# Split and one-hot work moved between VectorE, ScalarE and GpSimd in a four-stage cross-attention and expert kernel

**Profile.** How to read it: one execution, slowest core, us unless ns; L and a number is a source line. 1 busy time by engine, 2 the same in 40 slices (tenths; PEclk the granted TensorE clock), 3 DMA queues, 4 the chain that set the end, 5 groups by cost and what they waited for, 6 DMA issues and landing times.

```text
span 1072.6 us, 14393 instructions
## 1 busy us (share of the span) xinstructions
PE 681.3 (64%) x4061; PEld 420.9 (39%) x4061; DVE 666.6 (62%) x1746; ACT 305.5 (28%) x695; POOL 428.8 (40%) x379
## 2 busy tenths in 40 slices
PE   4639679569567620488889647575774111599992
PEld 2214334224223310367774223233342111487882
DVE  1738899999997966444446524455462777543444
ACT  1012232222222312144444214242432001144440
POOL 2302222327217167700005596876510470366551
PEclk9969799789798855699996578797885555599997
DMA  7476454536365314133332100000002500011114
GB/s 203 172 227 197 148 199 148 185 128 221 102 220 178 109 35 117 56 97 110 111 85 59 28 17 25 23 22 20 11 1 68 187 0 0 23 40 43 43 36 131
DMA packets 83594, 102.55 MB, mean 96 GB/s; under 512 B 11288, under 2 KB 66014, under 8 KB 83295
## 3 DMA queue, kind: packets, MB, share of 16 engines
q1 hardware_dynamic: 61566, 80.76, 23.7%
q0 software_dynamic: 6592, 13.51, 4.5%
q10 hardware_dynamic: 15360, 7.34, 2.4%
HBM read 81.92 MB, written 19.66 MB: 95 GB/s over the span
## 4 chain that ended last, share of the span: by engine, by line
DVE 35%; PE 34%; POOL 12%; issue 10%; DMA 5%; ACT 2%; SPq 1%; DVEq 0%; POOLq 0%; ACTq 0%
DVE oh L1074 4%; DMA oh<-index 4%; PE PS L1826 3%; DVE ctok L1064 3%; PE PS L1804 3%; POOL yb L581 3%; PE PS L1809 3%; POOL xs L549 2%; PE PS L1634 2%; DVE oh L1073 2%; POOL qhi L604 2%; DVE pk L1087 2%; PE PS L1817 2%; DVE pkr L1037 2%; PE PS L1594 2%
## 5 line engine op out<-in xcount | busy, mean ns | idle before, releaser
L581 POOL DMA_INDIRECT yb<-ys,yrow x64 | 63.3, 989 | 144.8 <-DMA ys<-y 120.0
L549 POOL DMA_INDIRECT xs<-xn,row x64 | 74.8, 1169 | 47.9 <-DVE row L1034 29.8
L1529 PE MATMUL PS<-ident,gs 128*128 128x128 f32 x320 | 57.7, 308 | 54.9 <-ACT vv L723 54.9
L715 ACT COPY gs<-PS 128x512 f32<-128x512 f32 x80 | 46.9, 586 | 113.7 <-PE PS L1520 103.7
L1515 PE MATMUL PS<-oh,T 128*128 128x512 bf16 x240 | 74.8, 425 | 4.9 <-DVE oh L1073 4.9
L1520 PE MATMUL PS<-oh,T 128*32 128x512 bf16 x960 | 75.8, 425 | 0.3 <-issue 0.3
L544 POOL TENSOR_TENSOR vv<-vv,coef 128x1280 f32<-128x1280 f32 x16 | 38.7, 2417 | 92.4 <-DVE coef L1057 92.0
L1529 PEld LDWEIGHTS PS<-ident,gs 128*128 128x128 f32 x320 | 37.6, 154 | 94.7 <-issue 90.9
L1204 DVE TENSOR_REDUCE nmx<-PS 128x4 f32<-128x616 f32 x64 | 48.8, 794 | 40.3 <-PE PS L1675 40.0
L723 ACT COPY vv<-PS 128x256 f32<-128x256 f32 x80 | 30.0, 375 | 140.1 <-DVE pk L1087 133.4
L1074 DVE TENSOR_SCALAR oh<-oh,pcol 128x2048 bf16<-128x2048 bf16 x80 | 69.4, 867 | 0.0
(11 more groups left out here) (361 smaller groups left out, 1844.8 us busy)
## 6 DMA issues: line engine op xcount, KB each, us to landing
oh<-index SPq DMA_DIRECT2D x80, 512.0 KB
oh<-index SPq DMA_DIRECT2D x80, 128.0 KB
x<-xs SPq DMA_DIRECT2D x96, 64.0 KB, 1.9
ys<-y ACTq DMA_DIRECT2D x48, 128.0 KB, 2.1
w0r<-in_w SPq DMA_DIRECT2D x1, 3072.0 KB, 14.1
xs<-nil SPq DMA_DIRECT2D x1, 2048.0 KB
wg1r<-in_wg SPq DMA_DIRECT2D x8, 256.0 KB, 5.8
wu1r<-in_wu SPq DMA_DIRECT2D x8, 256.0 KB, 5.9
```

Source lines behind the costliest of these rows:

```text
L549: pool.indirect_dma_start(xs[:], bass.IndirectOffsetOnAxis(ap=row0[:, QT * b + t, k:k + 1], axis=0), xn1[:, b % 2, t, :], None).then_inc(s ...
L581: pool.indirect_dma_start(yb[:, b % 2, t, k, :], None, ys[:], bass.IndirectOffsetOnAxis(ap=yrow0[:, QT * b + t, k:k + 1], axis=0))\
L715: act.copy(gs[:, g % 2, :], PS[:, 5 + g % 2, :]).then_inc(s["g_ev"], 1)
L1529: last = pe.transpose(PS[:, PT_BANK[m % 2], t * P:(t + 1) * P], gs[:, m % 2, t * P:(t + 1) * P], ident[:])
```

**Starting point.**

| what | value |
|---|---|
| median of 3 runs | 1067.35 us (1061.83 to 1072.75) |
| the profiled execution's own time | 1074.42 us |
| its span | 1072.6 us |
| busy: TensorE, VectorE, ScalarE, GpSimd | 681.3, 666.6, 305.5, 428.8 us |
| sampling, stretch 120 to 180 us: TensorE, VectorE, ScalarE, GpSimd busy | 52.15, 56.65, 18.05, 14.81 us of 60; DMA share 0.62 |
| sampling, stretch 300 to 360 us, the same | 40.85, 53.28, 16.76, 25.77 us of 60; DMA share 0.65 |
| attention, stretch 642 to 692 us, the same | 30.97, 22.95, 18.34, 37.24 us of 50 |
| ScalarE's copy of 128x512 samples (L715), x80 | 586 ns each |
| ScalarE's copy that makes `w0h` (L739), at 422.3 us | 5312 ns |
| VectorE's subtraction that makes `w0l` (L1138), at 427.6 us | 6559 ns |
| the three passes that make the result rows (L1133, L1134, L1135), from 413.9 us | 2291, 2291, 2286 ns |
| first product with `w0h` on TensorE | at 443.9 us |
| wait of the first sampling step for `oh` from DMA | 21.06 us from 45.56 us |

**Reference program.**

```python
x = x + deformable_attention(ctx, ctx, layernorm(x), mask)   # L0 attention, x is 4 x 512 x 128
x = x + experts_top4_of_32(layernorm(x))                     # L0 ffn
x = x + attention(layernorm(x), ctx, ctx)                    # L1 attention, 16 heads, 154 keys
x = x + experts_top2_of_8(layernorm(x))                      # L1 ffn, 20 Sinkhorn rounds

# deformable attention: per query, head and point (NK = 5), two neighbouring rows are sampled
x0 = jnp.floor(ix); dx = ix - x0; i0 = x0.astype(int32); i1 = i0 + 1
sk = 0.5 * ((1 - dx) * gather(Kh, i0) + dx * gather(Kh, i1))
sv = 0.5 * ((1 - dx) * gather(Vh, i0) + dx * gather(Vh, i1))
attn = softmax(einsum('bhqd,bhqkd->bhqk', Qh / sqrt(HD), sk))
ctx = einsum('bhqk,bhqkd->bhqd', attn, sv)

# L0 experts
topk_ids = top_k(sigmoid(x @ gate_w.T) + e_bias, 4)
out = sum over the four experts of combine * ((silu(x @ w1) * (x @ w3)) @ w2)
```

**Change tried.** The tail of the one-hot matrix is made on ScalarE by two activations (absolute value of the difference, then 1 minus it, cut off at 0) instead of one comparison on VectorE. The sampled values `vv` and the weights `coef` are laid out so that the ten summands that `combine` adds lie side by side; ScalarE writes `vv` at a stride for that. The parts of `post` lie in new slots, the last in slot 24 instead of 27, and in two of them the operation that another engine waits for comes first. The weights of the first experts are loaded ahead of the first index store; `w0h` is made in 8 pieces on ScalarE during the sampling, from step 44 on, and `w0l` in 4 pieces on VectorE in parts 10 and 15 of the last batch's `post`. The result rows are made in six pieces between tile pairs 16 and 26. The query split of the L1 attention, two operations on GpSimd, is one operation on VectorE, and GpSimd's gathers begin at slot -26 instead of -22 and its additions at -16 instead of -14.

```diff
@@ -39,7 +39,10 @@
 SCATTER_FIRST = 24
-POST_LAST = SCATTER_FIRST + QT - 1
+POST_SLOTS = {9: [9], 10: [10], 11: [11], 12: [13], 13: [14], 14: [15], 15: [16], 16: [17], 17: [19], 18: [20], 19: [21, 22],
+              20: [23], 21: [24], 22: [25], 23: [26], 24: [27]}
+POST_LAST = max(POST_SLOTS)
+HIGH_FIRST, HIGH_PIECES, LOW_PIECES = 44, 8, 4
 SLOTS_OH = 4
@@ -67,7 +70,7 @@
 MAX_FIRST = -4
-GATHER_FIRST, ADD_FIRST = -22, -14
+GATHER_FIRST, ADD_FIRST = -26, -16
 Q_SLOTS = {-7: 0, -5: 1, -4: 2, -2: 3}
@@ -224,11 +227,11 @@
         pk = ssb("pk", [P, NK, 2, QT * GH, HD])
-        vv = ssb("vv", [P, 3, NK, 2, QT * GH, HD])
+        vv = ssb("vv", [P, 3, QT * GH, HD, NK, 2])
         pkr = ssb("pkr", [P, NK, 2, QT * GH])
         ee = ssb("ee", [P, NK, QT * GH])
-        coef = ssb("coef", [P, 2, NK, 2, QT * GH])
+        coef = ssb("coef", [P, 2, QT * GH, NK, 2])
         sm = ssb("sm", [P, 3, QT * GH])
@@ -386,6 +389,10 @@
 
+        def piece(n, pieces):
+            width = E0 * 2 * I0 // pieces
+            return slice(n * width, (n + 1) * width)
+
         def steps():
@@ -395,7 +402,7 @@
             preps = [(b + 1, n)] if b + 1 < B and n < PREP_SLOTS else []
-            posts = [(b - d, n + STEPS * (d - 1)) for d in (2, 1) if 0 <= b - d < B and n + STEPS * (d - 1) <= POST_LAST]
+            posts = [(b - d, part) for d in (2, 1) if 0 <= b - d < B for part in POST_SLOTS.get(n + STEPS * (d - 1), ())]
             return preps, posts
@@ -421,6 +428,9 @@
 
+            sp.dma_start(w0r[:], a["w0"]).then_inc(s["experts0_in"], 16)
+            sp.dma_start(wd0[:], a["wd0"]).then_inc(s["experts0_in"], 16)
+
             def store_index(b):
@@ -442,9 +452,6 @@
                 spread(g)
-                if g == 2:
-                    sp.dma_start(w0r[:], a["w0"]).then_inc(s["experts0_in"], 16)
-                    sp.dma_start(wd0[:], a["wd0"]).then_inc(s["experts0_in"], 16)
 
@@ -539,8 +546,8 @@
                 pool.wait_ge(s["vv_used"], NK * (q + 1))
-                w = coef[:, q % 2].rearrange("p k s q -> p (k s q)").unsqueeze(2).to_broadcast([P, NK * 2 * QT * GH, HD])
-                v = vv[:, q % 3].rearrange("p k s q c -> p (k s q) c")
+                w = coef[:, q % 2].rearrange("p q k s -> p q (k s)").unsqueeze(2).to_broadcast([P, QT * GH, HD, NK * 2])
+                v = vv[:, q % 3].rearrange("p q c k s -> p q c (k s)")
                 pool.tensor_tensor(v, v, w, ALU.mult).then_inc(s["vw_ready"], 1)
@@ -596,15 +603,6 @@
 
-            def split_query(b, g):
-                u = NG * b + g
-                pool.wait_ge(s["side_read"], SIDE["q", b, g] + 1)
-                if b >= 2:
-                    pool.wait_ge(s["s_a"], NG * (b - 2) + g + 1)
-                c.link(pool.tensor_scalar(qhi[:, u % 2, :], qhi[:, u % 2, :].bitcast(F32), pcol[:, 3:4], None, ALU.mult))
-                pool.tensor_tensor(qf[:, b % 2, g, :], qtmp[:, u % 2, :], qhi[:, u % 2, :].bitcast(F32), ALU.add)\
-                    .then_inc(s["qf_ready"], 1)
-
             def add_beta(b):
@@ -621,11 +619,9 @@
                 gather_results(0, n)
-            for r in range(FRONT_FIRST, PERIOD * (B - 1) + BACK_LAST + 1):
+            for r in range(PERIOD + GATHER_FIRST, PERIOD * (B - 1) + BACK_LAST + 1):
                 for b in range(B):
                     q = r - PERIOD * b
-                    if q in Q_SLOTS:
-                        split_query(b, Q_SLOTS[q])
                     if q == -6:
@@ -703,10 +699,19 @@
 
+            def tail_one_hot(g):
+                slot = g % SLOTS_OH
+                tail = oh[:, slot, GH, :]
+                act.wait_ge(s["oh_in%d" % slot], 32 * (g // SLOTS_OH + 1))
+                logs.link(act.activation(tail, tail, ACT.Abs, bias=pcol[:, 1:2], scale=-1.0))
+                act.activation(tail, tail, ACT.Relu, bias=pcol[:, 6:7], scale=-1.0).then_inc(s["oh_tail"], 1)
+
             act.preload_act_table_set("natural_log_exp_and_others")
                 prep(0, n)
+            for g in range(OH_LEAD):
+                tail_one_hot(g)
             for g in steps():
@@ -720,23 +725,27 @@
                     pt = PS[:, PT_BANK[m % 2], :].rearrange("p (q v s c) -> p v s q c", q=QT * GH, v=2, s=2)
-                    act.copy(vv[:, q % 3, k], pt[:, 1]).then_inc(s["vv_used"], 1)
+                    act.copy(vv[:, q % 3, :, :, k, :], pt[:, 1].rearrange("p s q c -> p q c s")).then_inc(s["vv_used"], 1)
                 if g > NK and g % NK == 2 and g < ALL_STEPS + NK:
                     act.activation(ee[:], sc[:], ACT.Exp, scale=0.5 * INV_SQRT).then_inc(s["sc_exp"], 1)
+                if g + OH_LEAD < ALL_STEPS:
+                    tail_one_hot(g + OH_LEAD)
                 preps, posts = parts(g)
                     post(b, n)
+                if g >= HIGH_FIRST and (g - HIGH_FIRST) % 3 == 0 and (g - HIGH_FIRST) // 3 < HIGH_PIECES:
+                    cols = piece((g - HIGH_FIRST) // 3, HIGH_PIECES)
+                    act.wait_ge(s["experts0_in"], 32)
+                    act.copy(w0h[:, cols], w0r[:, cols]).then_inc(s["experts0_high"], 1)
 
                 act.dma_start(xs[bass.ds(row, P)], nil[:]).then_inc(s["fill_out"], 16)
-            act.wait_ge(s["experts0_in"], 32)
-            act.copy(w0h[:], w0r[:]).then_inc(s["experts0_high"], 1)
 
@@ -990,6 +999,11 @@
                     norm_stats(c, NB, rows, "var1")
+                if b == B - 1 and n in (10, 15):
+                    dve.wait_ge(s["experts0_high"], HIGH_PIECES)
+                    for i in range(2):
+                        cols = piece((n == 15) * 2 + i, LOW_PIECES)
+                        dve.tensor_tensor(w0l[:, cols], w0r[:, cols], w0h[:, cols].bitcast(F32), ALU.subtract).then_inc(s["experts0_low"], 1)
                 if n == 14:
@@ -1010,9 +1024,9 @@
                 if n == 20:
-                    dve.reduce_sum(rbi[:], roh[:].rearrange("p t k e -> p t e k"), AX_X)
+                    c.link(dve.reduce_sum(rbi[:], roh[:].rearrange("p t k e -> p t e k"), AX_X))
+                    dve.tensor_copy(rmask[:, 0:QT, :], rbi[:]).then_inc(s["mask_ready"], 1)
                     c.link(dve.tensor_tensor(rtmp[:], roh[:], rsc[:].unsqueeze(2).to_broadcast([P, QT, K0, E0]), ALU.mult))
-                    dve.tensor_copy(rmask[:, 0:QT, :], rbi[:]).then_inc(s["mask_ready"], 1)
                 if n == 21:
@@ -1029,9 +1043,9 @@
                     mine = slice(b * QT, (b + 1) * QT)
-                    c.tick(dve.tensor_copy(chosen[:, mine, :], rif[:, :, 0:K0]))
                     c.link(dve.reduce_sum(rowf[:, mine, :], rtmp[:], AX_X))
                     dve.tensor_copy(row0[:, mine, :], rowf[:, mine, :]).then_inc(s["rows_made"], 1)
+                    c.tick(dve.tensor_copy(chosen[:, mine, :], rif[:, :, 0:K0]))
 
@@ -1048,7 +1062,7 @@
                 dve.wait_ge(s["sc_exp"], q + 1)
-                w = coef[:, q % 2]
+                w = coef[:, q % 2].rearrange("p q k s -> p k s q")
                 c.link(dve.reduce_sum(sm[:, 1, :], ee[:].rearrange("p k q -> p q k"), AX_X))
@@ -1062,15 +1076,14 @@
                 dve.reduce_sum(ctok[:, :, g * GH * HD:(g + 1) * GH * HD],
-                               vv[:, q % 3].rearrange("p k s (t j) c -> p t (j c) (k s)", t=QT), AX_X).then_inc(s["comb_done"], 1)
+                               vv[:, q % 3].rearrange("p (t j) c k s -> p t (j c) (k s)", t=QT), AX_X).then_inc(s["comb_done"], 1)
 
                 dve.wait_ge(s["oh_in%d" % slot], 32 * (g // SLOTS_OH + 1))
-                tail, main = oh[:, slot, GH, :], oh[:, slot, 0:GH, :]
-                dve.tensor_scalar(tail, tail, pcol[:, 1:2], None, ALU.is_equal).then_inc(s["oh_tail"], 1)
+                main = oh[:, slot, 0:GH, :]
                 dve.tensor_scalar(main, main, pcol[:, 0:1], None, ALU.is_equal).then_inc(s["oh_main"], 1)
@@ -1125,17 +1138,24 @@
 
-            shape = [P, NT * K0, E0]
             ids = chosen[:].rearrange("p t k -> p (t k)")
             c.link(dve.scalar_tensor_tensor(out=skip, in0=ends, scalar=-float(P), in1=ebase[:], op0=ALU.mult, op1=ALU.add))
-            c.link(dve.tensor_tensor(tsel[:], ids.unsqueeze(2).to_broadcast(shape), irow[:, 0:E0].unsqueeze(1).to_broadcast(shape), ALU.is_equal))
-            c.link(dve.tensor_tensor(tsel[:], tsel[:], skip.unsqueeze(1).to_broadcast(shape), ALU.mult))
-            c.link(dve.reduce_sum(ids, tsel[:], AX_X))
-            dve.tensor_tensor(yrow0[:].rearrange("p t k -> p (t k)"), back, ids, ALU.subtract).then_inc(s["yrows_made"], 1)
-            dve.wait_ge(s["experts0_high"], 1)
-            dve.tensor_tensor(w0l[:], w0r[:], w0h[:].bitcast(F32), ALU.subtract).then_inc(s["experts0_low"], 1)
+
+            def result_rows(n):
+                part = slice(n % 2 * (NT * K0 // 2), (n % 2 + 1) * (NT * K0 // 2))
+                shape = [P, NT * K0 // 2, E0]
+                if n // 2 == 0:
+                    c.link(dve.tensor_tensor(tsel[:, part], ids[:, part].unsqueeze(2).to_broadcast(shape),
```

(26 more changed lines are left out.)

**Outcome.** New time over old: 0.9421, so faster.

The changed kernel took 1004.17 us (median of 4 runs, 1001.30 to 1008.06) against 1066.86 us before (1061.83 to 1072.75): 62.7 us less, a ratio of 0.9421 with a 95% interval from 0.9374 to 0.9467.

A forecast was written before the change was run, and what follows sets the result against it. It took VectorE to bound sampling and GpSimd to pace the attention and, by its scatter, the aftermath; 28 + 6 + 8 - 1 + 21 = 62 us gained gave 1005 us, range 980 to 1035 us.

The forecast's parts named there:

- the sampling: Sampling loop: VectorE, busy 53 to 57 of 60 us, bounds it; 48 us leave VectorE, 28 us counted as gained.
- the first wait: Start of sampling: loading the weights earlier takes 3 MB out of the wait for one-hot indices, about 6 us.
- the attention: L1 attention: GpSimd sets the pace; without query splits of 11.4 us per 50 us period, three periods give 7 us each.
- The two comparisons of durations: Sampling, VectorE: tail comparison of 0.41 us gone 80 times, 33 us; combine falls from 2.36 to about 1.4 us, 15 us.
- the share of it that was counted as gained: Sampling: 28 of 48 us taken off VectorE count, because DMA waits and TensorE's own steps come up next.
- ScalarE's passes: Sampling: ScalarE has room for two more passes of about 0.59 us a step.
- The way it named for a slower kernel: Sampling: ScalarE's two passes, 94 us, fall wholly into the sample-to-sample loop, giving about 1080 us; slower had chance 0.03.
- The aftermath: After sampling: GpSimd's scatter sets the pace; 5 us from making the low part and 3 us from result-row passes.
- the result rows: Aftermath: 3 us gained from the three result-row passes that slowed other scatters.
- with the low part hidden in the routing's waits: Aftermath: making the low part during routing waits removes the slowdown of a scatter, 6.36 instead of 0.97 us; 5 us.
- The expert stage: Expert stage: gives back about 1 us for the result-row passes.

**Why the prediction's total held and its terms did not.**

The forecast was 1005 us, and 1004.2 us was measured. Its sum of 62 us met the measured 62.7 us by luck, since its terms were wrong on both sides: the sampling was counted far too high, the first wait and the attention too low.

**The main cause is the attention.** The forecast said that GpSimd sets its pace, that the query splits are 11.4 us of its chain in each 50 us period, and that three periods give 7 us each, 21 us. The mechanism was right and the size too small: with only the query split on VectorE and the earlier slots of GpSimd, the kernel before went from 1065.77 to 1033.97 us, 31.8 us or a ratio of 0.9697 (0.9636 to 0.9757), and in the changed kernel the stage takes 198.9 instead of 232.5 us. The term counted only the busy time of the splits. In the rows of GpSimd (642 to 692 us) the splits also carried 7.8 us of waits for ScalarE's copy of the query, which itself waits for TensorE, while gathers of 0.97 us stood behind them in order. Busy time and waits are 11.4 + 7.8 = 19.2 us a period. The intervals between the ends of GpSimd's additions for one batch and the next were about 50 us before and are 31 and 36 us now. VectorE shows what that was worth: in the kernel before it waited 33.3 us for these additions, in three waits, and neither the changed kernel nor the kernel before with the attention part alone has such a wait. Not all of that reaches the end: these additions for the last batch end 70.7 us earlier, its last cost row 59.4 us earlier, since TensorE and VectorE then set the pace; 25.8 us of either were already there at the start of the stage. The earlier slots of GpSimd's gathers and additions are the smaller part: with them alone put back the kernel took 1008.43 us and the stage 5.8 us more; with the split alone put back it took 1017.93 us and the stage 20.4 us more. A part of the gain came with TensorE's clock: in this stage the mean granted clock rose from 0.79 to 0.86 of 2.4 GHz, and TensorE was busy for 137.2 instead of 143.7 us with 592 matmuls each time. No run separates this from the shorter chain of GpSimd.

**The earlier weight load** was counted at 6 us, from its bytes within the first wait; it gave 15.4 us in the trace, and with the load alone put back behind the third spread the kernel took 1020.95 us, 16.8 us more, with the first turned sample 13.9 us later. The step that failed is the reading of the 21.06 us wait: it was not the first sampling step that waited, as the forecast and the table of the kernel before had it, but the fourth, whose spread was issued directly behind 4.5 MB of weights on the same queue (the forecast counted 3 MB). It had to wait for nearly all of them, and VectorE, in order, with it.

**The sampling** was counted at 28 us, of 48 us taken off VectorE; its loop got 8.0 us shorter (6.5 to 12.7 us by the traces of three variants of the changed kernel that left it as it is). The two comparisons of durations were right: the tail comparison of 0.41 us is gone 80 times, and the combine fell from 2.36 to 1.48 us. The failing step is the share of it that was counted as gained. VectorE's busy time in the loop fell only from 291.6 us (in 319) to 265.0 us (in 310), and its idle time rose from 27.4 to 45.0 us.

- With the tail alone put back on VectorE the loop took 316.2 us, so 33 us of comparisons are worth 10.9 us. The lighter combine, still there beside the new slots of the routing and the pieces of the high part on ScalarE, left the loop no shorter than the 313.3 us before; it was not run alone.
- The combine used to run beside GpSimd's weighing of the values and to end with it; this is the kernel before, VectorE and then GpSimd (start us, us):

```profile
353.15 2.37 DVE L1064 TENSOR_REDUCE ctok<-vv 128x128 f32<-128x1280 f32 x1
355.45 0.43 DVE L1073 TENSOR_SCALAR oh<-oh,pcol 128x512 bf16<-128x512 bf16 x1
```

```profile
353.31 2.42 POOL L544 TENSOR_TENSOR vv<-vv,coef 128x1280 f32<-128x1280 f32 x1 [6.05 <-DVE coef L1057]
```

  In the changed kernel the shorter combine ends first, and the comparison behind it stretches from 0.74 to 2.04 us, until the weighing, which takes 2.71 us now, is over:

```profile
233.37 1.47 DVE L1078 TENSOR_REDUCE ctok<-vv 128x128 f32<-128x1280 f32 x1
234.76 2.04 DVE L1087 TENSOR_SCALAR oh<-oh,pcol 128x2048 bf16<-128x2048 bf16 x1
```

```profile
233.54 2.71 POOL L551 TENSOR_TENSOR vv<-vv,coef 128x1280 f32<-128x1280 f32 x1 [2.94 <-DVE coef L1071]
```

  So what the combine saved is, where the two engines meet in this way, given back by the next operation. That happened behind 5 of the 16 combines of the trace (comparisons of 1.78 to 2.05 us), 6.0 us in all, while the 16 combines saved 14 us. It is read from the traces; no run took GpSimd's weighing away.

The Trainium skill, page "SBUF — State Buffer", section "SBUF: two separate sides", says that VectorE and GpSimd share a pair of ports under an exclusive lock, held for a whole instruction, which a VectorE operation needs in a two-port mode, or with two inputs in SBUF against a GpSimd operation that reads SBUF. The trace agrees: the bf16 comparison took 2.04 us beside the weighing and 0.74 us without it, and the one-input reduction beside the weighing was not slowed (1.47 us, mean 1.48 us).

The waits for indices, 24.3 us, are not the cost of their bytes: with an eighth of the bytes the loop took 303.5 instead of 305.3 us in one run. What holds the loop beyond VectorE stays open between TensorE's own steps, the ring of four slots that ties the spreads to them, and the time from issue to landing, still 2.89 to 4.40 us on the chain with an eighth of the bytes; a deeper ring was not tried. The forecast gave ScalarE's passes 0.59 us each, from its copy; they took 0.72 us, 1.44 us a step. The way it named for a slower kernel did not come about: TensorE waited 23.2 us for the tail in all, 6.2 us of it once.

**The aftermath** was counted at 8 us and gave 5.6 us (7.0 to 7.4 us by the traces of five variants of the changed kernel that left it as it is). The 8 us were 5 us for the low part and 3 us for the result rows. The step that failed is "with the low part hidden in the routing's waits". VectorE does wait there, but GpSimd does not: it scatters the rows of the last two batches one after the other, from 359.9 to 407.0 us, and this is the chain. The pieces of the low part fell on it; VectorE and GpSimd in the changed kernel:

```profile
361.19 3.42 DVE L1006 TENSOR_TENSOR w0l<-w0r,w0h 128x1536 fp32r<-128x1536 f32 x2
...
369.08 3.42 DVE L1006 TENSOR_TENSOR w0l<-w0r,w0h 128x1536 fp32r<-128x1536 f32 x2
```

```profile
361.22 2.57 POOL L556 DMA_INDIRECT xs<-xn,row  x1 [0.30 <-issue]
364.09 1.36 POOL L556 DMA_INDIRECT xs<-xn,row  x1 [0.30 <-issue]
...
369.59 3.75 POOL L556 DMA_INDIRECT xs<-xn,row  x1 [0.30 <-issue]
```

A scatter takes 0.97 us otherwise, so the pieces cost 1.6 + 0.4 + 2.8 = 4.8 us on the chain, where the one large subtraction cost 5.4 us. The collision was moved more than removed: 0.6 us instead of 5 us. The result-row passes had slowed two scatters of the kernel before, to 2.00 and 2.02 us, so taking them away gave 2.1 us instead of 3 us. The largest piece of the 5.6 us was in no term of the forecast. In the kernel before, GpSimd stood idle between the scatters of the two batches, because VectorE had not made the row numbers of the last batch:

```profile
407.08 1.69 POOL L549 DMA_INDIRECT xs<-xn,row  x1 [3.37 <-DVE row L1034]
```

In the changed kernel no scatter of this stretch waits for rows; GpSimd's idle time ahead of each is 0.30 to 0.32 us behind the first. That is 3.1 us. The trace shows that the wait is gone; no run put the new slots of the routing back alone.

**The expert stage** was to give back 1 us for the result rows. It gave back 1.4 us in the trace, but with the same pieces in it the stage took 120.3 to 124.3 us in the traces of five variants, against 120.1 us before. So the size of this term is not resolved.

**What to carry to other kernels.**

An operation on an engine that works in order costs its busy time and the waits ahead of it, so moving it off the engine that sets the pace can be worth both, until other engines set it. A large load on a queue can be paid by the next small one behind it, as the fourth spread did here with 21.06 us, so it belongs where that queue has nothing urgent to follow. Work taken off a busy engine is worth what the next dependency leaves: look at what ran beside it on the engine that shares its port, and at the other engines of the stretch, before counting it.

**What the runs showed of the hardware.**

- A VectorE operation with two inputs in SBUF, 128x80, took 3.11 us when it began just ahead of GpSimd's 2.71 us weighing, and ended with it; its usual time is 0.24 us (changed kernel, VectorE and GpSimd):

```profile
227.60 3.11 DVE L1059 TENSOR_TENSOR sc<-sc,sm 128x80 f32<-128x80 f32 x1
```

```profile
227.89 2.71 POOL L551 TENSOR_TENSOR vv<-vv,coef 128x1280 f32<-128x1280 f32 x1
```

- The same holds the other way for GpSimd's indirect DMAs: beside VectorE's float32 subtraction a scatter took 2.57, 3.75 and, with the whole low part, 6.36 us instead of 0.97 us.
- ScalarE needs 0.72 us for 128x512 bf16 in place, more than the 0.59 us of its 128x512 float32 copy from PSUM.
- GpSimd's weighing of the same 128x1280 values took 2.77 us instead of 2.42 us in the new layout, in which the weights are repeated over a middle axis.
